# Two pairs of stages of a graph kernel made into one stage each: adjacency transposition with the first projection, and heads' output product with features and keys

## Chip, cores and metric

One Trainium2 chip (trn2), one core. The metric is the device time of one execution of the whole program in microseconds, the median of the runs. TensorE, VectorE, ScalarE and GpSimd (POOL) work in parallel and are ordered by semaphores; DMAs are issued from SyncE's queue (SP) and from POOL's.

## The reference, cut to what matters

Four graph layers follow each other on N = 2048 nodes with 512 features; each adds its result to x. The change touches the first layer's start and end and the second layer's start.

```
h = relu(layernorm(x))                                  # before every layer
# layer 0, 16 heads of 32
seq = h @ W_seq                                         # 2048 x 512, as 16 heads
score1, score2 = seq . a1, seq . a2                     # per head and node
attn = softmax(leaky_relu(score1[i] + score2[j]) where adj)
x = x + elu((attn @ seq) @ W_out + b_out)
# layer 1, two steps
R = (adj + I) / rowsum(adj + I)
Q, K = h @ W1, h @ W3;  logits = (Q @ W2) @ K.T         # then top-p attention
Z += (R @ Xf) @ U1[s] + (A @ Xa) @ U2[s]
```

Since the score of a head is a product of `seq` with a vector, it is also a product of `h` with a 512 x 32 matrix: W_seq times a block matrix that holds a1 and a2 of each head.

## The kernel before, in words

The program is a row of stages. Each is a function that opens `pr.stage()`, allocates its buffers and semaphores, and writes one instruction stream for each engine in a Block; at its end all engines meet, and the stage's semaphores are cleared. Nothing of one stage runs beside the next. All the stages of the change go over 16 tiles of 128 rows (NT = 16), with 512 columns as 4 blocks of 128 (KC = 4). The order of work on each engine is written by hand: `one_ahead` (L64) lets an engine prepare tile t+1 before it finishes tile t, `in_chunks` (L71) does the statistics of four tiles at once and then the tiles.

`transpose_adjacency` (L157): SP loads 128 x 2048 f32 rows into one of two `raw` buffers, each again after the cast of the tile before in it; VectorE sums the rows for the degree (L187) and casts to bf16 (L189); TensorE turns 16 blocks of 128 x 128 (L203); ScalarE copies them into the resident `adjT` (L212).

`heads_project` (L312), with `norm_and_turn` (L235) for layer norm and transposes: VectorE does statistics (L268), normalizes (L286) and cuts at zero (L288, relu); TensorE turns h (L298) in f32; ScalarE copies to `hT` (L305); TensorE multiplies by W_seq (L382); ScalarE copies out (L398); VectorE multiplies by a1 and a2 (L358) and sums per head (L365, L366); POOL stores `seq`. `heads_factors` (L408) and two passes of `heads_attend` follow. `heads_project` loads its weights behind the first chunk of x.

`heads_out` (L948): turn the heads' result (L997), copy (L1018), product with W_out (L1005), bias and elu on VectorE and ScalarE (L1039 to L1047, Exp at L1023), add x (L1050), store. `y` has two buffers, and L1039 waits for the store of the tile two before. SP loads `hid` in the same loop as pairs of x tiles.

`features_keys` (L1062): reads back x1, the same norm and turn, then keys and queries (L1148), the features h @ U1 for both steps (L1154, two PSUM buffers for each), the small product with W2 (L1158); ScalarE copies keys (L1169, L1170, L1178), splits off the high part (L1173), scales the base (L1176), middle part (L1180); VectorE adds and subtracts (L1128, L1129, L1132); POOL stores h, base and parts. Two `carry` stages (L223, their DMA at L231) write the keys to memory and read them back, since the resident adjacency lies in between. Then `top_attention` runs twice. In it a search for a threshold (`search`, with `single_out`, whose passes are L1701 and L1708) goes over 8 groups of 256 rows in all; groups in which a row is not settled repeat `single_out`, by a branch on the data; a third level halves 24 times.

`norm_project` (L1830), a later stage, is written straight, without loops, and computes its scores (8 heads) by TensorE: products of the turned weights with the blocks first (L1967), then per tile projection (L1987) and scores (L1989). `mlp_project` has both an Exp (L2262) and a Sqrt (L2302) on ScalarE.

The two loops that hold the order of VectorE and TensorE in the projection:

```
in_chunks(dve, 2, lambda q: f["dve_stats"](dve, q), lambda i, u: f["dve_norm"](dve, i, u, f["turn_done"]), score)
one_ahead(pe, lambda i, u: f["pe_turn"](pe, i, u), project)
```

Of the kernel before, what the change touches and what calls it, by code (L numbers as in the profile page):

```python
# [156 lines left out]
def transpose_adjacency(pr, c, adj):  # L157

    nc = pr.nc
    adjT, inv_deg = c["adjT"], c["inv_deg"]  # L160
    with pr.stage():
        raw = [pr.sb(f"raw{u}", [P, N]) for u in range(2)]
        cast = [pr.sb(f"cast{u}", [P, N], BF16) for u in range(2)]
        turned = [pr.ps(f"turned{u}", [P, NT, P], BF16) for u in range(2)]
        loaded = [pr.sem(f"loaded{u}") for u in range(2)]
        cast_done = pr.sem("cast_done")
        turn_done = pr.sem("turn_done")
        kept = pr.sem("kept")
        order = pr.sem("order_degree")
        block = pr.block()  # L170

        @block.sync
        def _(sp):
            for u in range(2):
                sp.dma_start(raw[u][:], adj[cols(u, P), :]).then_inc(loaded[u], 16)
            with sp.Fori(1, NT // 2) as i:
                for u in range(2):
                    sp.wait_ge(cast_done, 2 * i + u + 1)
                    sp.dma_start(raw[u][:], adj[cols(2 * i + u, P), :]).then_inc(loaded[u], 16)

        @block.vector
        def _(dve):
            dve.sem_inc(cast_done, 2)
            with dve.Fori(0, NT // 2) as i:
                for u in range(2):
                    dve.wait_ge(loaded[u], 16 * i + 16)
                    nc.vector.tensor_reduce(inv_deg[:, bass.ds(2 * i + u, 1)], raw[u][:], AX.X, ALU.add)  # L187
                    dve.wait_ge(turn_done, 2 * i + u + 1)
                    nc.vector.tensor_copy(cast[u][:], raw[u][:]).then_inc(cast_done, 1)  # L189
            link = Link(dve, order)  # L190
            dve.wait_ge(cast_done, NT + 2)
            link(nc.vector.tensor_scalar(inv_deg[:], inv_deg[:], 1.0, 1e-12, ALU.add, ALU.max))
            link(nc.vector.reciprocal(inv_deg[:], inv_deg[:]))

        @block.tensor
        def _(pe):
            pe.sem_inc(turn_done, 2)
            with pe.Fori(0, NT // 2) as i:
                for u in range(2):
                    pe.wait_ge(cast_done, 2 * i + u + 3)  # L200
                    pe.wait_ge(kept, 2 * i + u + 1)
                    for j in range(NT):
                        ins = nc.tensor.transpose(turned[u][:, j, :], cast[u][:, j * P:(j + 1) * P], c["id16"][:])  # L203
                    ins.then_inc(turn_done, 1)

        @block.scalar
        def _(act):
            act.sem_inc(kept, 2)
            with act.Fori(0, NT // 2) as i:
                for u in range(2):  # L210
                    act.wait_ge(turn_done, 2 * i + u + 3)
                    nc.scalar.copy(adjT[:, :, cols(2 * i + u, P)], turned[u][:]).then_inc(kept, 1)  # L212
# [8 lines left out]


def carry(pr, dst, src):  # L223

    with pr.stage():
        carried = pr.sem("carried_stored")
        block = pr.block()

        @block.sync
        def _(sp):  # L230
            sp.dma_start(dst, src).then_inc(carried, 16)  # L231
            sp.wait_ge(carried, 16)
# [77 lines left out]


def heads_project(pr, c, x_dram, w, a1, a2, seq_dram, scores, H, DH):  # L312


    nc = pr.nc
    with pr.stage():
        f = norm_and_turn(pr, c, x_dram)
        wsb = pr.sb("w", [P, KC, D])
        arow = pr.sb("arow", [P, 2, D])
        seq = [pr.sb(f"seq{u}", [P, D]) for u in range(2)]  # L320
        prod = [pr.sb(f"prod{v}", [P, H, DH]) for v in range(2)]
        proj = [pr.ps(f"proj{u}", [P, D]) for u in range(2)]
        w_loaded, a_loaded = pr.sem("w_loaded"), pr.sem("a_loaded")
        proj_done, seq_done, scored = pr.sem("proj_done"), pr.sem("seq_done"), pr.sem("scored")
        stored = [pr.sem(f"stored{u}") for u in range(2)]
        order = pr.sem("order_scores")
        block = pr.block()

        @block.sync
        def _(sp):  # L330
            def weights():
                sp.dma_start(wsb[:], w.rearrange("(k p) n -> p k n", p=P)).then_inc(w_loaded, 16)
                for v, a in enumerate((a1, a2)):
                    sp.dma_start(arow[:, v, :], a.broadcast_to([P, D])).then_inc(a_loaded, 16)

            f["load"](sp, weights)

        @block.gpsimd
        def _(pool):
            with pool.Fori(0, NT // 2) as i:  # L340
                for u in range(2):
                    pool.wait_ge(seq_done, 2 * i + u + 3)
                    pool.dma_start(seq_dram[cols(2 * i + u, P), :], seq[u][:]).then_inc(stored[u], 16)
            for u in range(2):
                pool.wait_ge(stored[u], 16 * (NT // 2))

        @block.vector
        def _(dve):
            dve.sem_inc(f["h_done"], 2)
            dve.sem_inc(scored, 2)  # L350

            def score(i, u):
                t = 2 * i + u
                dve.wait_ge(a_loaded, 32)
                dve.wait_ge(seq_done, t + 3)
                link = Link(dve, order, t * 3)
                for v in range(2):
                    ins = nc.vector.tensor_tensor(prod[v][:].rearrange("p h d -> p (h d)"), seq[u][:],  # L358
                                                  arow[:, v, :], ALU.mult)
                    if v == 0:  # L360
                        ins.then_inc(order, 1)
                        link.k += 1
                    else:
                        link(ins)
                nc.vector.tensor_reduce(scores[:, 0, t, :], prod[0][:], AX.X, ALU.add)  # L365
                link(nc.vector.tensor_reduce(scores[:, 1, t, :], prod[1][:], AX.X, ALU.add))  # L366
                dve.sem_inc(scored, 1)

            in_chunks(dve, 2, lambda q: f["dve_stats"](dve, q), lambda i, u: f["dve_norm"](dve, i, u, f["turn_done"]), score)

        @block.tensor
        def _(pe):
            pe.sem_inc(f["turn_done"], 2)
            pe.sem_inc(proj_done, 2)

            def project(i, u):
                t = 2 * i + u
                pe.wait_ge(w_loaded, 16)
# [569 lines left out]
def heads_out(pr, c, hid_dram, x_dram, out_dram, w, brow):  # L948

    nc = pr.nc  # L950
    with pr.stage():
# [27 lines left out]
        def _(pool):  # L979
# [4 lines left out]
            for u in range(2):  # L984
                pool.wait_ge(stored[u], 16 * (NT // 2))
# [1660 lines left out]
def build(nc, ins, out, stop=99):  # L2646
    pr = Program(nc)
    root = ExitStack()
    with root:
# [27 lines left out]
        with nc.sbuf_tensor("adjT", [P, NT, N], BF16) as adjT:  # L2677
# [6 lines left out]
            if stop == 0:  # L2684
                return
# [37 lines left out]
```

## Time and profile before

| | us |
|---|---|
| median of 3 runs | 3890.22 |
| the runs | 3885.02 to 3893.01 |
| the profiled execution's own time | 3890.57 |
| its span | 3888.7 |
| TensorE busy (weight loads beside it) | 3226.4 (2182.9) |
| VectorE busy | 2489.2 |
| ScalarE busy | 1452.3 |
| GpSimd busy | 497.8 |
| DMA | 305.42 MB, mean 79 GB/s |

The span runs from the first to the last instruction. Matmuls are pipelined, so a busy TensorE is not at its peak; an f32 product of 128 x 128 by 128 x 512 appears as two entries. Since stages end in barriers, the profile is read stretch by stretch: the boundaries used are the first instruction or DMA issue of each stage, at 2.86, 78.68, 181.37 (heads_factors), 870.73 (heads_out), 996.22 (features_keys), 1177.26 and 1181.49 (carry), 1186.62 (top_attention) and 2482.30 us (norm_project).

### The profile page before, as it was taken

The numbers are of one execution on the slowest core, as the hardware profiler recorded it, in microseconds if no ns is written. First come the engines' busy times: TensorE is split into PE (matmuls) and PEld (weight loads), VectorE is DVE, ScalarE is ACT, GpSimd is POOL, SyncE is SP. The second block draws the span as 40 slices with busy tenths as digits, with TensorE's granted clock in tenths as the row PEclk, the third lists the DMA queues.
The fourth block names the chain that finished last, engine by engine and source line by source line (L and its number), as shares of the span: only waits on it lengthen the run. The fifth ranks groups of instructions, "written<-read, shape, count | busy, mean of one in ns | idle before, by whom it ended". The sixth has DMA issues, their size and how long they took to land. (4 is left out here: it accounts for less than half of the span.)

```text
span 3888.7 us, 70809 instructions
## 1 busy us (share of the span) xinstructions
PE 3226.4 (83%) x27568; PEld 2182.9 (56%) x27568; DVE 2489.2 (64%) x3520; ACT 1452.3 (37%) x1961; POOL 497.8 (13%) x602
## 2 busy tenths in 40 slices
PE   3698989987696799997778995665958979999999
PEld 3378977973344544444546563335857856644444
DVE  6637973983335888713999997358988944223333
ACT  4238863961233223323232310127656634211111
POOL 0002000000122500102512121120111110000000
PEclk9899999998897899998899997787989989999999
DMA  6106110113325300003422220441010131111120
GB/s 221 56 22 222 54 27 33 43 41 121 137 89 179 117 22 17 22 17 106 157 89 92 92 87 33 188 162 39 30 33 26 31 124 66 56 72 57 61 71 30
DMA packets 165500, 305.42 MB, mean 79 GB/s; under 512 B 65128, under 2 KB 90600, under 8 KB 157800
## 3 DMA queue, kind: packets, MB, share of 16 engines
q1 hardware_dynamic: 138608, 215.78, 16.7%
q0 software_dynamic: 26768, 88.10, 5.9%
q8 instruction: 64, 1.05, 0.1%
q14 instruction: 60, 0.49, 0.0%
HBM read 205.07 MB, written 97.71 MB: 78 GB/s over the span
## 5 line engine op out<-in xcount | busy, mean ns | idle before, releaser
L1477 PE MATMUL o<-Xa,WT 128*128 128x512 f32 x1024 | 446.1, 594 | 0.0
L680 PE MATMUL acc<-R,M 128*128 x12288 | 397.5, 194 | 18.3 <-DVE M L630 15.7
L680 PEld LDWEIGHTS acc<-R,M 128*128 128x128 bf16 x12288 | 388.0, 98 | 31.7 <-issue 27.1
L1634 DVE SCALAR_TENSOR_TENSOR below<-E,th 128x2048 bf16<-128x2048 f32 x160 | 386.7, 2472 | 1.4
L1501 PE MATMUL zps<-XW,edges 128*128 128x256 bf16 x3072 | 347.7, 277 | 46.5 <-DMA edges<-tiles_dram 18.0
L892 PE MATMUL acc<-R,above 128*128 x2048 | 365.4, 250 | 24.9 <-DVE under L848 24.6
L696 ACT ACTIVATE M<-arow,fac 128x2048 bf16<-128x2048 f32 x192 | 365.4, 2000 | 10.1 <-DMA arow<-arow_dram 10.1
L892 PE MATMUL acc<-R,under 128*128 x2048 | 364.5, 249 | 0.0
L1501 PEld LDWEIGHTS zps<-XW,edges 128*128 128x128 bf16 x3072 | 304.2, 99 | 93.1 <-issue 47.6
L832 ACT ACTIVATE above<-arow,fac 128x1024 bf16<-128x1024 f32 x256 | 277.9, 1140 | 137.2 <-PE acc L892 127.6
L1477 PEld LDWEIGHTS o<-Xa,WT 128*128 128x128 f32 x1024 | 193.6, 191 | 240.2 <-issue 240.2
L630 DVE TENSOR_TENSOR M<-M,adjT 128x2048 bf16<-128x2048 bf16 x192 | 223.8, 1218 | 151.4 <-ACT M L696 149.2
L2505 PE MATMUL zps<-hT,qT 128*128 128x512 f32 x512 | 233.8, 601 | 7.8 <-DMA qT<-q_dram 5.3
L2525 PE MATMUL o<-V,eT 128*128 128x512 f32 x512 | 222.4, 592 | 0.0
L892 PEld LDWEIGHTS acc<-R,above 128*128 128x128 bf16 x2048 | 200.8, 98 | 33.8 <-issue 22.1
L892 PEld LDWEIGHTS acc<-R,under 128*128 128x128 bf16 x2048 | 200.1, 98 | 9.3
L552 PE MATMUL total<-R,adjT 128*128 x1536 | 184.5, 281 | 11.0 <-ACT R L533 10.6
L846 DVE TENSOR_TENSOR above<-above,adjT 128x2048 bf16<-128x2048 bf16 x128 | 178.8, 1397 | 18.4 <-ACT above L832 18.1
L2583 DVE SCALAR_TENSOR_TENSOR z<-zps,row,a 128x2048 f32<-128x2048 f32 x16 | 37.6, 2350 | 229.3 <-PE zps L2505 229.3
L1762 DVE MAX8 head<-E 128x8 f32<-128x2048 f32 x32 | 72.6, 2286 | 168.1 <-ACT E L1530 166.0
L552 PEld LDWEIGHTS total<-R,adjT 128*128 x1536 | 147.9, 96 | 47.8 <-issue 12.4
L848 DVE TENSOR_TENSOR under<-adjT,above 128x2048 bf16<-128x2048 bf16 x128 | 169.6, 1325 | 4.4
(335 smaller groups left out, 4907.5 us busy)
## 6 DMA issues: line engine op xcount, KB each, us to landing
edges<-tiles_dram SPq DMA_DIRECT2D x64, 512.0 KB, 3.7
arow<-arow_dram SPq DMA_DIRECT2D x24, 1024.0 KB, 4.9
raw<-in_adj SPq DMA_DIRECT2D x16, 1024.0 KB, 4.8
a<-in_adj SPq DMA_DIRECT2D x16, 1024.0 KB, 6.8
XW<-parts SPq DMA_DIRECT2D x16, 768.0 KB, 8.2
seq_dram<-seq POOLq DMA_DIRECT2D x32, 256.0 KB, 2.3
seq<-seq_dram SPq DMA_DIRECT2D x64, 128.0 KB, 2.2
tiles_dram<-adjT POOLq DMA_DIRECT2D x16, 512.0 KB, 9.1
```

Of the source, the lines that this page charges most:

```text
L552: nc.tensor.matmul(total[k][:].rearrange("p (h w) -> p h w", w=W), adjT[:, 4 * i + b, cols(HALF * half + k, P)], R5[:, 4 * i + b, p, :, 1, :],
L630: ins = nc.vector.tensor_tensor(M[j % NM][:], M[j % NM][:], adjT[:, j, :], ALU.min)
L680: ins = nc.tensor.matmul(acc[t // per][:, t % per].rearrange("p v w -> p (v w)"), M[m][:, t * P:(t + 1) * P], R[:, bass.ds(j, 1), p, cols( ...
L696: nc.scalar.activation(M[j % NM][:], arow[u][:], ACT.Relu, bias=fac[:, 5, j, bass.ds(h0 + h, 1)], scale=STEEP).then_inc(raw_done, 1)
L832: nc.scalar.activation(above[jp % NB][:, v, :], arow[h % 2][:, half * NH:(half + 1) * NH], ACT.Relu, bias=fac[:, 5, 2 * jp + v, h0 + h:h0 ...
L846: nc.vector.tensor_tensor(above[m][:], above[m][:], edge, ALU.min).then_inc(mask_done, 1)
L892: ins = nc.tensor.matmul(acc[k][:, v].rearrange("p q w -> p (q w)"), mask[j // 2 % NB][:, j % 2, k * P:(k + 1) * P], R[:, j, v, bass.ds(h, ...
L1477: ins = nc.tensor.matmul(o[:], WT[u % 2][:, j, :], Xa[:, j, :], start=(j == 0), stop=(j == NT - 1))
L1501: ins = nc.tensor.matmul(zps[:, b, 0:HALF_D], edges[b % 2][:, j, :], XW[:, j, p, :], start=(j + p == 0), stop=(j == NT - 1 and p == PARTS ...
L1634: ins = nc.vector.scalar_tensor_tensor(out=junk[u], in0=Ev[:, u, :], scalar=th[:, u:u + 1], in1=Ev[:, u, :], op0=ALU.is_ge, op1=ALU.mult, ...
L2505: ins = nc.tensor.matmul(zps[:, n * 512:(n + 1) * 512], qT[u][:, k, :], kT[:, k, n * 512:(n + 1) * 512], start=(k == 0), stop=(k == KC - 1))
L2525: ins = nc.tensor.matmul(o[:], eT[:, j, :], V[:, j, :], start=(j == 0), stop=(j == NT - 1))
```

## The change

`adjacency_project` takes the place of `transpose_adjacency` and `heads_project`, `out_features` that of `heads_out` and `features_keys`. Both are written straight, with the tiles of the two former stages interleaved on each engine. The layer's x1 and h are no longer read back; x1, h, base and parts are still stored. The scores of layer 0 come from TensorE, by a weight matrix that the kernel makes at the stage's start from two new inputs; relu moves into ScalarE's copy of the turned h there, while in `out_features` it stays on VectorE. `raw` has three buffers, x four; in `out_features` hid, x, y and h have four, while the PSUM tiles of the features have one each. The keys stay in SBUF, in `keys0`, for the whole program, so both `carry` stages go; the last attention's `zo` and `new` are laid into it. The helpers that are not shown (`spread`, `norm`, `cast_rows`, `root`, `copy_rows`, `elu`, `split`, `keys_and_high`, `rest_of` and their like) issue the instructions of the old stages, with constant waits. In `out_features` `exps` is Exp and `spread` is Sqrt on ScalarE; `rest_of` copies the second half of the keys and the middle part.

```diff
-def transpose_adjacency(pr, c, adj):
+def adjacency_project(pr, c, adj, x_dram, w, w_turned, a_blocks, seq_dram, scores, H, DH):
+    RAWS, RING = 3, 4
...
         @block.sync
+            load_x(0)
+            load_raw(0)
+            sp.dma_start(wts[:], w_turned.rearrange("(k p) n -> p k n", p=P)).then_inc(wt_loaded, 16)
+            sp.dma_start(blocks[:], a_blocks.rearrange("(k p) n -> p k n", p=P)).then_inc(wt_loaded, 16)
+            load_x(1)
+            load_raw(1)
+            sp.dma_start(wsb[:], w.rearrange("(k p) n -> p k n", p=P)).then_inc(w_loaded, 16)
+            load_x(2)
+            load_raw(2)
+            load_x(3)
+            for t in range(RAWS, NT):
+                sp.wait_ge(cast_done, t - RAWS + 1)
+                load_raw(t)
+                if t >= RING:
+                    sp.wait_ge(h_done, t - RING + 1)
+                    load_x(t)
...
         @block.vector
+            spread(0)
+            spread(1)
+            norm(0)
+            for t in range(NT):
+                cast_rows(t)
+                if t + 1 < NT:
+                    norm(t + 1)
+                if t + 2 < NT:
+                    spread(t + 2)
...
         @block.tensor
+            def scorers():
+                pe.wait_ge(wt_loaded, 32)
+                for m in range(KC):
+                    for k in range(KC):
+                        ins = nc.tensor.matmul(sc[:, m * 2 * H:(m + 1) * 2 * H], wts[:, k, m * P:(m + 1) * P], blocks[:, k, :],
+                                               start=(k == 0), stop=(k == KC - 1))
...
+            def project(t):
...
+                pe.wait_ge(hT_done, t + 1)
+                if t:
+                    pe.wait_ge(seq_done, t)
+                for k in range(KC):
+                    nc.tensor.matmul(sc[:, 0:2 * H], hT[t % 2][:, k, :], wa[:, k, :], start=(k == 0), stop=(k == KC - 1))
+                for k in range(KC):
+                    ins = nc.tensor.matmul(proj[t % 2][:], hT[t % 2][:, k, :], wsb[:, k, :], start=(k == 0), stop=(k == KC - 1))
...
+            scorers()
+            turn_h(0)
+            for t in range(NT):
+                turn_rows(t)
+                if t + 1 < NT:
+                    turn_h(t + 1)
+                project(t)
...
         @block.scalar
+                nc.scalar.activation(hT[t % 2][:], turned_h[:], ACT.Relu).then_inc(hT_done, 1)
...
+            root(0)
+            act.wait_ge(wa_done, 1)
+            nc.scalar.copy(wa[:].rearrange("p k n -> p (k n)"), sc[:, 0:KC * 2 * H]).then_inc(wa_out, 1)
+            root(1)
+            copy_h(0)
+            for t in range(NT):
+                copy_rows(t)
+                if t + 2 < NT:
+                    root(t + 2)
+                if t + 1 < NT:
+                    copy_h(t + 1)
+                copy_out(t)
...
-def carry(pr, dst, src):
-def heads_project(pr, c, x_dram, w, a1, a2, seq_dram, scores, H, DH):
-def heads_out(pr, c, hid_dram, x_dram, out_dram, w, brow):
-def features_keys(pr, c, x_dram, h_dram, keys, w1, w2, w3, u0, u1, parts_dram, base_dram):
+def out_features(pr, c, hid_dram, x_dram, out_dram, w, brow, h_dram, keys, w1, w2, w3, u0, u1, parts_dram, base_dram):
+    RING = 4
...
         @block.gpsimd
+            for t in range(-1, NT):
+                if t + 1 < NT:
+                    pool.wait_ge(y_done, t + 2)
+                    pool.dma_start(out_dram[cols(t + 1, P), :], y[(t + 1) % RING][:]).then_inc(y_stored[(t + 1) % RING], 16)
+                    pool.wait_ge(h_done, t + 2)
+                    pool.dma_start(h_dram[cols(t + 1, P), :], h[(t + 1) % RING][:]).then_inc(h_stored[(t + 1) % RING], 16)
+                if t >= 0:
...
         @block.tensor
+            def features(t):
+                u = t % 2
+                if t == 0:
+                    pe.wait_ge(w_loaded, 48)
+                    pe.wait_ge(u_loaded, 32)
+                else:
+                    pe.wait_ge(copied, t)
+                    pe.wait_ge(rest_done, t)
+                    pe.wait_ge(base_done, t)
+                pe.wait_ge(hT_done, t + 1)
...
+            turn_o(0)
+            turn_o(1)
+            product(0)
+            for t in range(NT):
+                if t + 2 < NT:
+                    turn_o(t + 2)
+                if t + 1 < NT:
+                    product(t + 1)
+                turn_h(t)
+                features(t)
...
         @block.scalar
+            copy_o(0)
+            copy_o(1)
+            exps(0)
+            spread(0)
+            for t in range(NT):
+                if t + 2 < NT:
+                    copy_o(t + 2)
+                copy_h(t)
+                if t + 1 < NT:
+                    exps(t + 1)
+                keys_and_high(t)
+                if t + 1 < NT:
+                    spread(t + 1)
+                rest_of(t)
...
         @block.vector
+            elu(0)
+            norm(0)
+            for t in range(NT):
+                if t + 1 < NT:
+                    elu(t + 1)
+                    norm(t + 1)
+                split(t)
...
 def top_attention(...
-            z, zo, new = ([pr.sb(f"{n}{u}", [P, D]) for u in range(2)] for n in ("z", "zo", "new"))
+            z = [pr.sb(f"z{u}", [P, D]) for u in range(2)]
+            zo, new = ([room[:, (2 * v + u) * D:(2 * v + u + 1) * D] for u in range(2)] for v in range(2))
...
 def layout(inputs):
-    ins["a01"] = np.tile(a["L0_gnn_a1"], 16).reshape(1, D)
-    ins["a02"] = np.tile(a["L0_gnn_a2"], 16).reshape(1, D)
+    ins["w0_turned"] = a["L0_gnn_W_seq"].T
+    ins["a0_blocks"] = head_blocks(np.tile(a["L0_gnn_a1"], (16, 1)), np.tile(a["L0_gnn_a2"], (16, 1)), 16)
```

## Rows read from the trace of the kernel before

**Rows 1.** Stretches: busy PE, PEld, DVE, ACT, POOL (count); clock, DMA share, GB/s.

```profile
2.86:78.68 75.82, 30.16 (x256) 25.97 (x256) 54.48 (x34) 40.11 (x24) 0.00 (x0) 1.00 0.61 221
78.68:181.37 102.69, 70.95 (x192) 32.95 (x192) 68.98 (x136) 20.42 (x38) 8.80 (x16) 0.92 0.28 97
...
870.73:996.22 125.49, 76.57 (x192) 34.60 (x192) 45.30 (x80) 17.87 (x32) 8.66 (x16) 0.83 0.32 111
996.22:1177.26 181.04, 144.86 (x480) 72.99 (x480) 58.81 (x120) 51.38 (x117) 34.44 (x64) 0.93 0.32 118
1177.26:1186.62 9.36, 0.00 (x0) 0.00 (x0) 0.00 (x0) 0.00 (x0) 0.00 (x0) 0.50 0.57 224
```

**Rows 2.** Groups by line, 0 to 1100 us: busy us, mean ns | idle before, releaser.

```profile
L187 DVE TENSOR_REDUCE inv_deg<-raw 128x2048 f32 x16 | 36.5, 2282 | 20.4 <-DMA raw<-in_adj 20.4
L203 PE MATMUL turned<-id,cast 128*128 128x128 bf16 x256 | 30.2, 311 | 46.3 <-DVE cast L189 46.3
...
L358 DVE TENSOR_TENSOR prod<-seq,arow 128x512 f32<-128x512 f32 x32 | 20.7, 687 | 12.4 <-ACT seq L398 12.4
...
L365 DVE TENSOR_REDUCE scores<-prod 128x512 f32 x12 | 8.2, 686 | 1.7 <-DVE prod L358 0.5
```

**Rows 3.** Who waited for whom, 870 to 1187 us: total us, times, longest.

```profile
DVE y L1039 <- DMA x<-y: 52.1, 14, 4.8
```

**Rows 4.** Timeline of features and keys: start us, us, engine line op, idle before.

```profile
1020.79 1.13 PE L1148 MATMUL kq<-hT,w 128*128 128x128 f32 x8 [0.76 <-ACT keys L1178]
...
1021.76 7.03 PE L1154 MATMUL p<-u,hT 128*128 128x512 f32 x16
...
1029.08 0.66 PE L298 MATMUL hturned<-id,h 128*128 128x128 f32 x4
...
1164.00 0.43 PE L1158 MATMUL qw<-qT,w 64*64 64x128 f32 x2
...
1168.57 1.07 POOL L1111 DMA_DIRECT2D parts<-parts  x2 [1.43 <-DVE parts L1132]
```

**Rows 5.** Timeline of norm_project, a later stage with its scores by TensorE.

```profile
2494.74 7.01 PE L1967 MATMUL sc<-blocks,wt 128*128 128x16 f32 x32 [24.45 <-DMA blocks<-in_a_blocks]
...
2516.43 3.60 PE L1987 MATMUL proj<-w,hT 128*128 128x512 f32 x8
...
2519.87 0.96 PE L1989 MATMUL sc<-wa,hT 128*128 128x16 f32 x8
```

**Rows 6.** Timeline of the first projection.

```profile
88.25 0.43 DVE L288 TENSOR_SCALAR h<-h 128x512 f32<-128x512 f32 x1
...
88.73 1.12 PE L298 MATMUL hturned<-id,h 128*128 128x128 f32 x4 [12.30 <-DVE h L288]
...
97.49 0.66 PE L298 MATMUL hturned<-id,h 128*128 128x128 f32 x4 [1.17 <-DVE h L288]
...
98.25 0.58 ACT L305 COPY hT<-hturned 128x512 f32<-128x512 f32 x1 [1.17 <-PE hturned L298]
...
175.98 0.58 ACT L398 COPY seq<-proj 128x512 f32<-128x512 f32 x1 [2.85 <-PE proj L382]
```

**Rows 7.** Timeline of the transposition, VectorE's first instruction.

```profile
7.84 2.29 DVE L187 TENSOR_REDUCE inv_deg<-raw 128x2048 f32 x1 [7.84 <-DMA raw<-in_adj]
```

**Rows 8.** Timeline of the heads' output product, start and a tile at full pace.

```profile
880.96 6.06 PE L1005 MATMUL prod<-w,hT 128*128 128x512 f32 x8
...
957.99 0.66 PE L997 MATMUL turned<-id,hid 128*128 128x128 f32 x4 [1.48 <-ACT hT L1018]
...
958.49 3.60 PE L1005 MATMUL prod<-w,hT 128*128 128x512 f32 x8
```

**Rows 9.** Timeline of ScalarE in mlp_project.

```profile
3207.89 1.28 ACT L2262 ACT_TABLE_LOAD   x1
3209.19 1.06 ACT L2262 ACTIVATE e<-low 128x1024 f32<-128x1024 f32 x1
```

**Rows 10.** Groups by line, VectorE, 1186 to 2482 us, both attentions.

```profile
L1708 DVE MAX8 top<-below 128x8 f32<-128x2048 f32 x52 | 119.1, 2290 | 1.9
```

More of the change, by code:

```diff
@@ L173, in _, with load_x @@
         def _(sp):
-            for u in range(2):
[L175 to L179, printed above, removed]
+            def load_x(t):
+                sp.dma_start(x[t % RING][:], x_dram[cols(t, P), :]).then_inc(x_loaded[t % RING], 16)
@@ L181, in _ @@
         @block.vector
         def _(dve):
[L183 to L190, printed above, removed]
@@ L196, in _ @@
         def _(pe):
[L197 to L204, printed above, removed]
+            def scorers():
[4 more added lines that the diff above has]
+                                               start=(k == 0), stop=(k == KC - 1))
+                ins.then_inc(wa_done, 1)
@@ new lines, in turn_rows, with turn_h @@
+            def turn_rows(t):
+                pe.wait_ge(cast_done, t + 1)
+                if t >= 2:
+                    pe.wait_ge(kept, t - 1)
+                for j in range(NT):
+                    ins = nc.tensor.transpose(turned_a[t % 2][:, j, :], cast[t % 2][:, j * P:(j + 1) * P], c["id16"][:])
+                ins.then_inc(turn_a_done, 1)
+            def turn_h(t):
+                pe.wait_ge(h_done, t + 1)
+                if t:
+                    pe.wait_ge(hT_done, t)
+                for k in range(KC):
+                    ins = nc.tensor.transpose(turned_h[:, k, :], h[t % 2][:, k * P:(k + 1) * P], c["id32"][:])
+                ins.then_inc(turn_h_done, 1)
@@ L206, in _, with root @@
+            scorers()
[5 more added lines that the diff above has]
+                project(t)
         @block.scalar
         def _(act):
[L208 to L212, printed above, removed]
+            def root(t):
+                act.wait_ge(mv_done, t + 1)
+                nc.scalar.activation(std[t % RING][:], mv[t % RING][:, 1:2], ACT.Sqrt, bias=c["eps"][:, 0:1]).then_inc(std_done, 1)
@@ L309, in norm_and_turn @@
     return f
-def heads_project(pr, c, x_dram, w, a1, a2, seq_dram, scores, H, DH):
[L315 to L378, printed above, removed]
-                pe.wait_ge(f["hT_done"], t + 3)
-                pe.wait_ge(seq_done, t + 1)
-                for k in range(KC):
-                    ins = nc.tensor.matmul(proj[u][:], f["hT"][u][:, k, :], wsb[:, k, :],
-                                           start=(k == 0), stop=(k == KC - 1))
-                ins.then_inc(proj_done, 1)
-            one_ahead(pe, lambda i, u: f["pe_turn"](pe, i, u), project)
-        @block.scalar
-        def _(act):
-            act.sem_inc(f["hT_done"], 2)
-            act.sem_inc(seq_done, 2)
-            def copy_out(i, u):
-                t = 2 * i + u
-                act.wait_ge(proj_done, t + 3)
-                act.wait_ge(scored, t + 1)
-                act.wait_ge(stored[u], 16 * i)
-                nc.scalar.copy(seq[u][:], proj[u][:]).then_inc(seq_done, 1)
-            in_chunks(act, 1, lambda q: f["act_std"](act, q), lambda i, u: f["act_hT"](act, i, u, proj_done), copy_out)
@@ L1186 @@
+            elu(0)
+            norm(0)
+            for t in range(NT):
+                if t + 1 < NT:
+                    elu(t + 1)
+                    norm(t + 1)
+                split(t)
 P_TOP = 0.9
```

442 lines of the change are left out of this document (238 added, 204 removed).

## The prediction

> **What bounds the kernel now.** I read first the stretches of the span by stage [rows 1]. Four stages and a pair of copies are touched: the transposition of the adjacency matrix (75.8 us), the first projection (102.7), the heads' output product (125.5), features and keys (181.0), and the two copies of the keys (9.4). Together they are 494.4 us of 3888.7. TensorE is busy in them for 30, 71, 77, 145 and 0 us: none of the first three is at its limit, the fourth nearly is. Then I asked per stage who waits. In the transposition VectorE idles 20.4 us for `raw` [rows 2]: two buffers, each reloaded only after its cast. In the projection VectorE is busy 69 us, of which scores (L358 twice, L365 and its twin L366) make 2.74 us of each of 16 tiles; they stand between the copy-out of one tile and the norm of the next [rows 2]. In the output product VectorE waits 52.1 us in 14 places for the store of `y`, of which there are two buffers [rows 3]. In features and keys the product pair of 7.03 us is followed at once by the next tile's transposes [rows 4], and TensorE hardly rests. The end of the program is far away from all this and nothing else runs beside these stages (each ends in a barrier), so what they get shorter, the span gets shorter.
>
> **Transposition with projection.** Per tile the joined stage has:
> - TensorE: 16 bf16 transposes, 4 f32 transposes, projection, and 4 new matmuls for the scores. Projection start to scores start is 2519.87 - 2516.43 = 3.44 us, the scores then hold the engine some 0.86 (0.96 busy with its tail; here 32 columns, not 16) [rows 5]. The f32 transposes took 1.12 us at 88.73 and 0.66 at 97.49 [rows 6]: the lower and the higher clock level (1.2 and 2.4 GHz), with 0.5 us to the next instruction at the higher. (The granted-clock column reads 1.00 in the first stage; I go by these durations.) The bf16 ones took 1.89 us a tile (30.2 us for all 256) [rows 2], where TensorE idled 46 of 76 us. The trace has none right behind dense matmuls. Bounds: 1.9 (no change) and 0.95 (half, as the two clock levels are to each other). I take 1.0, since behind 4.3 us of matmuls they are nearest to the f32 ones, which did speed up. Sum: 1.0 + 0.5 + 3.44 + 0.86 = 5.8 us; bounds 5.7 and 6.7.
> - VectorE: 54.5 / 16 = 3.4 for reduce and cast; of the projection's 69.0 / 16 = 4.3 the scores' 2.74 go, and relu's 0.43 [rows 6], which moves to ScalarE's copy at no cost. Left 1.1, and about 0.3 more as statistics come tile by tile: 4.8 us. It is covered by TensorE's 5.8; if that cover went (VectorE at 6), the stage would be 3 us longer.
> - ScalarE: 40.1 / 16 = 2.5 (with loop-head table loads that vanish) and 1.3, plus 0.17 for the scores: under 4. Its copy of scores and seq (0.8 us) must end before the next projection; 1.5 us of transposes stand between.
> - DMA: 16.8 MB of adjacency, 4.2 of x, 4.2 of stores, 2.1 of weights (one megabyte more than before): 27.3 MB in 120 us is 228 GB/s, against 221 GB/s at a share of 0.61 now, that is 362 at a share of 1 [rows 1] (estimate). SP passes these loads in the tiles' order; POOL's queue has only the seq stores. With three buffers a reload has two tiles' time: the 20.4 us go.
> - Start: VectorE began at 7.84 with 1 MB in [rows 7], so 2.1 us latency at 362 GB/s. Turned weights and blocks stand behind x0 and raw0, 2.4 MB: ready at 2.9 + 2.1 + 6.6 = 11.6. The 16 score-weight products take 7.0 [rows 5]: 18.6. Then at the lower level 1.1 + 1.9 + 1.1, and a projection half at either level 7: 30. A new wait: ScalarE takes root(1) only behind the copy of the score weights (18.7), so VectorE's norm(1) waits for it, and spread(2) and the cast of tile 1 behind that; cast at 24, wanted at 30: hidden.
> - Sum: 30 + 15 x 5.8 = 117, and 5.4 from the last copy-out to the next stage, as 175.98 to 181.37 now [rows 1, 6]: 122.4. Against 181.4: **-59 us**.
>
> **Output product with features and keys.** TensorE per tile, start to start at the higher level: transposes of `hid` 0.50 [rows 8], product 3.44 as above; transposes of `h` and copy, exposed since the keys' product needs them at once, 0.76 + 0.58 + 0.06 = 1.40 [rows 6]; keys 0.97, features and the small product behind them 7.32 [rows 4]. Sum 13.6 us. With PSUM buffers of features no longer doubled, features(t) wait for VectorE's reads of tile t-1; between lie 5.3 us of other TensorE work.
> - The order is the risk. With 0.4 to 0.7 us an instruction of 512 columns (0.43 at 88.25, 0.69 of L358), VectorE does elu(t+1), norm(t+1), split(t), ScalarE exps(t+1), keys_and_high(t), spread(t+1), rest_of(t). From the start of iteration t: product(t+1) ends 4.0; VectorE's sum and minimum 5.2; ScalarE (copy of h until 5.3), a table load 1.3 and exp 0.6: 7.2; VectorE's four instructions 9.8; ScalarE after p1 (9.8) two copies 11.1, table load and root 12.7; VectorE's norm 14.0, rest 14.7, base 15.4. h(t+1) is needed at 13.6 + 3.9 = 17.5, base at 18.9. Slack 3.5 us each, so nothing is exposed.
> - The table loads are new: Exp and Sqrt alternate 16 times, 32 loads of 1.28. The nearest rows are those at 3207.89, where the exp starts 1.30 after its load [rows 9]. ScalarE then has 1.1 + 3.2 + 2.6 = 6.9 of 13.6 us. Cover gone, they would cost 41 us. The Trainium skill (ScalarE: Activation LUTs, What ACT_TABLE_LOAD costs) puts a drain of about 1.4 us to each load, 2.66 a switch; by that h(t+1) would be ready at 16.8, still before 17.5, and the sum would stay. These rows show no drain.
> - VectorE has (45.3 + 58.8) / 16 = 6.5 us, DMA 1.7 MB a tile in 13.6 us; POOL issues 5 stores a tile, 0.54 each, in an order in which parts(t-1) stand behind y and h of t: a four-deep ring for y and h keeps them off. The 52 us of waits go.
> - Start: first product 10.2 us after the stage's start, as now, 6.1 at the lower level [rows 8]: 16.3; elu and norm chain 8.5 to 9; transposes: first keys product at 25.5. TensorE idled 4 us before it, so 2.3 for the lower level: tile 0 ends at 36. Thirteen tiles of 13.6, one of 13.1 (no tile 16 to turn), the last 9.8: 236. Tail: now 4.6 from last qw to the parts' issue, then 8.7 [rows 1, 4]; the high part is split earlier, so 3.0 + 8.7 = 11.7. End at 248 after 870.7, where 1186.6 - 870.7 = 315.9 now, both copies of keys included (their 9.4 us are gone with certainty). **-68 us**.
> - The last attention's buffers in the room of the old keys move no work: 0. Longer straight-line code: norm_project is written so and its TensorE shows no fetch gap in [rows 5]; 0, at most a few us.
>
> **Sum.** The profiled execution took 3890.57, 0.35 over the median of the runs, 3890.22. 3890.6 - 59 - 68 = 3763.
>
> **Rivals.**
> - A, forecast: TensorE sets both joined stages. 3763, own range 3745 to 3778. Chance 0.60.
> - B: the order of waits, not TensorE, sets the second joined stage. For it: three handoffs a tile between VectorE and ScalarE, each with one instruction late, eat 3.5 us; against: all terms above are start to start. 1 to 2.5 us a tile more is 16 to 40 us: 3779 to 3803. Chance 0.20.
> - C: bf16 transposes stay at 1.9 us, or raw loads share the queues with x and the stores badly, period 6.7: +14, 3777. Against: the f32 rows. Chance 0.13.
> - D: TensorE stays at the lower level in both, since transposes and waits break up its work. Place: all PE instructions there; price 15 x 5 = 75 and 16 x 12 = 192 us, together 267; it decides from 127 / 267, about half of the tiles at the lower level. Time 4030. For: the output product stage, with gaps of 3 us, shows a clock of 0.83 [rows 1]; against: features and keys, with gaps of 0.7, stayed at the higher level for its 7.03 us rows, and gaps here are no longer. The Trainium skill (TensorE: Matmul & The Clock Gate, PE-mode transpose) says transposes don't raise the clock as matmuls do; by that the first joined stage, with 1.5 of 5.8 us in them, is nearer to this rival. The trace has f32 transposes at the higher duration right behind matmuls [rows 6]. Chance 0.02.
> - E: rounding of the scores changes which groups of top_attention repeat their search. 13 single_out rounds ran, 52 / 4 [rows 10]; one more or less is 8 passes of 2.3 and some 4 us of small ones, 23 us. A new third level (24 halvings of 4 passes) would cost some 240 and end at 4000; it needs a row with more than 8 values left. Chance 0.04 for 3740 or 3786, 0.01 for the last.
>
> **Numbers.** Faster A, B, C and most of E (0.965), within 0.2% (7.8 us, what a measurement of this kernel tells from no change) 0.005, slower D and E's last (0.03). Range: A with its bounds (DMA start 5 us quicker, period 5.7, h chain hidden better: 3740) and B up to two us a tile: 3738 to 3798.
>
> **What would show it.** Right: bf16 transposes near 1.0 us a tile; last projection near 116; the next stage at 122; features' first rows 13.6 apart, idle only before the keys' product (`hT`); 32 table loads of 1.28 with no PE wait on `h`; no `keys_dram`. Wrong: PE idle before `turned_h` released by VectorE's `h` (B), bf16 transposes of 1.9 or DVE idle on `raw` (C), matmul pairs of 1.06 us (D), L1701's successor not x52 (E).

## The result and the profile after

The changed kernel takes **3755.97 us** (median of 4 runs, 3753.49 to 3756.53) against 3890.16 (4 runs); ratio 0.9656, 95% interval 0.9644 to 0.9668. The forecast was 3763, with a range of 3738 to 3798. The profiled execution took 3756.53 us, its span is 3754.8.

The stretches by stage come first, as in [rows 1]; the columns are the same.

```profile
2.86:119.50 116.64, 99.60 (x608) 66.61 (x609) 77.15 (x99) 53.51 (x83) 10.23 (x16) 0.99 0.65 235
119.50:811.61 692.11, 622.50 (x14000) 551.97 (x14000) 491.65 (x487) 456.56 (x374) 19.88 (x18) 0.95 0.20 61
811.61:1057.25 245.64, 211.41 (x672) 105.15 (x672) 107.91 (x208) 112.85 (x192) 43.10 (x80) 0.94 0.36 127
1057.25:3754.80 2697.55, 2278.07 (x12448) 1462.88 (x12448) 1769.41 (x2663) 865.76 (x1377) 423.82 (x477) 0.93 0.21 74
```

The first joined stage ends at 119.50 where the second old stage ended at 181.37: -61.9 us. The second takes 245.6 where its old parts and the two copies of the keys took 316.1: -70.4. (Its end is taken here at the first instruction of the next stage, 1057.25, so the old end is 1186.80, 0.2 us behind the boundary of [rows 1], which is a DMA issue.) The heads' stages between, whose code is the same, took 692.1 against 689.4, and all behind 2697.6 against 2701.9; the profiles of the experiments have 690 to 695 and 2696 to 2706 there, so these 2.7 and 4.4 us are put down to neither part of the change. The sum is 133.9 us.

A tile of the first joined stage (timeline, TensorE's rows and the ones that feed it; start, duration, idle before):

```profile
48.85 1.06 PE L271 MATMUL turned_a<-id,cast 128*128 128x128 bf16 x16
49.74 0.61 PE L279 MATMUL turned_h<-id,h 128*128 128x128 f32 x4
50.18 0.98 PE L290 MATMUL sc<-wa,hT 128*128 128x32 f32 x8
51.00 3.68 PE L292 MATMUL proj<-w,hT 128*128 128x512 f32 x8
...
52.12 0.33 SPq L190 DMA_DIRECT2D raw<-in_adj  x1
52.49 0.43 SPq L187 DMA_DIRECT2D x<-in_x  x1
...
54.51 1.06 PE L271 MATMUL turned_a<-id,cast 128*128 128x128 bf16 x16
54.64 0.70 DVE L222 BATCH_NORM_STATS2 stats<-x 128x6 f32<-128x512 f32 x1 [1.46 <-DMA x<-in_x]
```

From transpose to transpose it is 5.66 us with no idle on TensorE: it sets the pace. The 16 bf16 transposes take 1.06 us where they took 1.89 [rows 2]. But VectorE waits for x, whose load SP issues behind a megabyte of adj. By the groups of the whole stage that is 25.3 us, 11.5 of them for the first two loads at the start:

```profile
L222 DVE BATCH_NORM_STATS2 stats<-x 128x6 f32<-128x512 f32 x16 | 11.1, 692 | 25.3 <-DMA x<-in_x 25.3
```

A tile of the second joined stage, from transpose of h to the next transpose of `hid` (timeline; PE, ScalarE and VectorE):

```profile
887.93 0.60 PE L1085 MATMUL turned_h<-id,h 128*128 128x128 f32 x4
...
888.56 0.58 ACT L1141 COPY hT<-turned_h 128x512 f32<-128x512 f32 x1 [2.42 <-PE turned_h L1085]
...
889.16 1.28 ACT L1131 ACT_TABLE_LOAD   x1
...
889.29 1.13 PE L1099 MATMUL kq<-hT,w 128*128 128x128 f32 x8 [0.77 <-ACT hT L1141]
890.26 7.03 PE L1103 MATMUL p<-u,hT 128*128 128x512 f32 x16
890.46 0.63 ACT L1131 ACTIVATE e<-low 128x512 f32<-128x512 f32 x1
...
895.09 1.28 ACT L1135 ACT_TABLE_LOAD   x1
896.38 0.29 ACT L1135 ACTIVATE std<-mv,eps 128x1 f32<-128x1 f32 x1
...
897.56 0.43 DVE L1214 TENSOR_SCALAR h<-h 128x512 f32<-128x512 f32 x1
897.58 0.66 PE L1067 MATMUL turned_o<-id,hid 128*128 128x128 f32 x4
```

TensorE's only idle moment is 0.77 us for hT, the transposed h that ScalarE copies. The next h is ready at 897.99; its transpose starts one period of 13.58 after 887.93, at 901.51: the slack is the 3.5 us forecast. An activation starts 0.01 to 0.02 us behind the end of its table load.

### The profile page after: what moved, and what is told of

It reads as the page before. It is cut to its first block and busy times, and to the rows that moved or that the text cites. A ratio compares the mean times of both kernels' runs of the same rounds, so it can differ in the third digit from the quotient of the medians.

```text
span 3754.8 us, 69880 instructions
## 1 busy us (share of the span) xinstructions
PE 3211.6 (86%) x27728; PEld 2186.6 (58%) x27728; DVE 2446.1 (65%) x3456; ACT 1488.7 (40%) x2024; POOL 498.6 (13%) x602
```

## The experiments

The kernel before was run again beside each group of experiments: its medians are 3890.7 us for e1 to e4, 3888.7 for e5 to e8 and 3887.5 for e9 to e12. A difference of medians across groups is therefore uncertain by some 3 us; the ratios are against the group's own runs of before.

**Each pair alone.** Nothing but the one pair is joined; e1 keeps the carries, e2 has the keys in SBUF.

```diff
-            transpose_adjacency(pr, c, ins["adj"])
-            heads_layer(heads_attend, lambda scores: heads_project(
+            heads_layer(heads_attend, lambda scores: adjacency_project(
```

> Only the transpose and the first projection are joined; the heads' output product, the features stage and both carries are those of before. Theory (the gains are read stage by stage and add up): the second stage again starts near 119.5 us in its span, the time is 3890 - 62 = 3828 us, and the 2.7 us that the stages between them gave back in the changed kernel are there again if they belong to this part (3831). Rival (the parts help each other, for example through the room in SBUF or the clock carried from stage to stage): the time is away from 3828 by more than 6 us, and this run and the one of the second pair alone do not add up to the 134 us of the whole change.

3827.08 us, ratio 0.9834 (0.9818 to 0.9851): -63.6 against its own runs of before.

> Only the heads' output product and the features are joined, with the keys kept in SBUF; transpose and first projection are those of before, scores by VectorE. Theory: the joined stage takes 245 us against 315.9 (with the carries), and the time is 3890 - 70 = 3820 us, or 3816 if the 4 us that the stages behind it got shorter belong to this part. Rival: part of the 70 us came from the first part, through the clock at the stage's start; then the joined stage takes 250 us or more.

3816.79 us, ratio 0.9810 (0.9793 to 0.9826): -73.9. The joined stages take 116.9 and 243.4 us in the two profiles. The sum is 137.5, the whole change 134.2, each median being uncertain by some 3: the parts add up within that, and neither is seen to help the other.

**The scores back on VectorE**, in the joined first stage; TensorE's score weights and score products, and their loads, are left out.

```diff
-                for k in range(KC):
-                    nc.tensor.matmul(sc[:, 0:2 * H], hT[t % 2][:, k, :], wa[:, k, :], start=(k == 0), stop=(k == KC - 1))
...
+                for v in range(2):
+                    nc.vector.tensor_tensor(prod[v][:].rearrange("p h d -> p (h d)"), seq[t % 2][:],
+                                            arow[:, v, :], ALU.mult).then_inc(order_sc, 1)
...
+                nc.vector.tensor_reduce(scores[:, 0, t, :], prod[0][:], AX.X, ALU.add).then_inc(scored, 1)
```

> The changed kernel with the scores of the joined first stage computed by VectorE again (two products and two sums of 128x512 a tile), no scorers and no product with them on TensorE. Theory: VectorE has 5.1 + 4 x 0.69 = 7.8 us a tile and becomes the bound over TensorE's 5.2, so the stage takes 16 x 7.8 + 14 of start and 5 of end = 140 to 148 us instead of 116.6, and the time is 3780 to 3788 us: the move of the scores is worth 24 to 32 us of the 62, only because the stages are joined. Rival: the loads bound the stage (235 GB/s in it), and then TensorE's 5.66 us were not the period's cause: the time stays within 8 us of 3756.

3773.00 us, ratio 0.9700 (0.9684 to 0.9717): 17 us more than the changed kernel. Two tiles of the timeline:

```profile
64.22 1.22 DVE L241 CAST cast<-raw 128x2048 bf16<-128x2048 f32 x1
...
65.50 1.07 PE L280 MATMUL turned_a<-id,cast 128*128 128x128 bf16 x16 [0.71 <-DVE cast L241]
...
71.53 1.22 DVE L241 CAST cast<-raw 128x2048 bf16<-128x2048 f32 x1
...
72.80 1.07 PE L280 MATMUL turned_a<-id,cast 128*128 128x128 bf16 x16 [2.36 <-DVE cast L241]
```

The period is 7.3 us and TensorE waits for the cast: VectorE is the bound, as the theory says. The sizes miss: the stage is 129.9 us long, not 140 to 148. Of the 14 us that are missing to the middle of that, 8 are the period, 7.3 and not 7.8; the rest is the start, 14 us put where VectorE begins its first sum over adj some 7.5 us into the stage. So the move of the scores is worth 13 us by the stage and 17 by the medians, with the 7 us of making the score weights already paid.

**The old stages with more buffers**, nothing joined.

```diff
-        raw = [pr.sb(f"raw{u}", [P, N]) for u in range(2)]
+        raw = [pr.sb(f"raw{u}", [P, N]) for u in range(3)]
...
+        y = [pr.sb(f"y{u}", [P, D]) for u in range(4)]
```

> The kernel of before, nothing joined, with three buffers for the rows of adj in the transpose (two before) and four for y in the heads' output product (two before). It asks what the two waits of the old profile were worth without any joining. Theory of the prediction (a reload has two tiles' time; four y buffers let the store go): the 20.4 us of waits on adj fall to under 6, the transpose takes 60 to 64 us instead of 75.8; the 52.1 us of waits on y go, and the output product takes 92 to 102 us instead of 125.5 (TensorE's 76.6 and the start): time 3845 to 3855. Rival: the loads set the rate and the waits only change their name; each stage stays within 5 us of what it was.

3839.15 us, ratio 0.9866 (0.9850 to 0.9883). The two stages by the windows view:

```profile
2.86:65.60 62.74, 30.17 (x256) 26.00 (x256) 53.77 (x34) 40.11 (x25) 0.00 (x0) 1.00 0.74 267
...
859.52:941.32 81.80, 64.80 (x192) 31.81 (x192) 45.31 (x80) 17.88 (x33) 8.66 (x16) 0.90 0.49 170
```

Against [rows 1] the transposition is 13.1 us shorter and the output product 43.7. The product beats even my range of 92 to 102 us for its stage: TensorE's clock, 0.83 before, is 0.90 without the gaps, and its busy time falls from 76.6 to 64.8 us. What stays of the transposition's waits is one of 7.8 us, the first load. The two stages give 56.8 us and the medians 51.5; in this profile the heads' stages and all behind are 6 us longer than in that of before, with unchanged code. So some 52 of the change's 134 us were to be had by buffers alone.

**Smaller rings in the joined stages.**

```diff
-    RAWS, RING = 3, 4
+    RAWS, RING = 2, 4
...
-        hid, x, y, h = ([pr.sb(f"{n}{u}", [P, D]) for u in range(RING)] for n in ("hid", "x", "y", "h"))
+        hid, x = ([pr.sb(f"{n}{u}", [P, D]) for u in range(RING)] for n in ("hid", "x"))
+        y, h = ([pr.sb(f"{n}{u}", [P, D]) for u in range(2)] for n in ("y", "h"))
```

> The changed kernel with two buffers for adj rows (three) in the joined first stage, and two buffers each for y and h (four) in the joined second. It asks whether the additional buffers or the longer tile of the joined stages ended the old waits of 20.4 and 52.1 us. Theory: the longer tile did. A reload issued at the end of the cast lands in 4.7 us and is wanted 5.7 + 5.7 - 3.5 = 7.9 us later; a store has 27 us. First stage within 3 us of 116.6, second within 2 of 245.5, time 3753 to 3760. Rival: loads of x and adj share the queues so that a reload takes 8 us or more, and then each such tile waits: first stage 125 us or more.

3805.34 us, ratio 0.9788 (0.9772 to 0.9804), 49 us more than the changed kernel. The windows of its two joined stages, then two of the waits of the first (total us, times, longest):

```profile
2.86:169.49 166.63, 122.84 (x608) 80.93 (x609) 77.16 (x98) 53.96 (x83) 9.58 (x16) 0.84 0.46 165
859.56:1103.49 243.93, 209.62 (x672) 103.95 (x672) 107.91 (x208) 112.94 (x191) 43.26 (x80) 0.95 0.35 127
```

```profile
DVE stats L221 <- DMA x<-in_x: 76.5, 14, 7.7
...
PE turned_a L270 <- DVE cast L238: 29.8, 9, 6.7
```

The second stage does not mind (243.9): with tiles of 13.6 us a ring of two is enough there, and the ring of four did not end the wait for stores. The first is 50 us longer. The theory misses it; the rival has its size (125 us or more) and not its cause, since the wait is not on adj but on x. My sum had looked at the adj reload alone. SP issues x(t) behind adj(t), which with two buffers waits for the cast of t-2, and VectorE wants x(t) right behind that cast. Not all of the 50 us are waiting: TensorE waits 29.8 us for casts, against 2.9 in the changed kernel, and it is busy 122.8 us instead of 99.6 for the same work, at a clock of 0.84 instead of 0.99.

**Two adj buffers, x a turn ahead in SP's queue.** The diff is against the changed kernel; `RAWS` is 2 here as well, and the second stage has the changed kernel's rings.

```diff
             for t in range(RAWS, NT):
+                if t >= 3 and t + 1 < NT:
+                    sp.wait_ge(h_done, t + 1 - RING + 1)
+                    load_x(t + 1)
                 sp.wait_ge(cast_done, t - RAWS + 1)
                 load_raw(t)
-                if t >= RING:
-                    sp.wait_ge(h_done, t - RING + 1)
-                    load_x(t)
```

> The joined first stage with two buffers for adj rows, as in the run with small rings, but with x's loads a turn ahead of adj's; the rest is the changed kernel. The run with small rings made that stage 50 us longer. Theory: with two buffers the turn's wait on the cast comes one tile later, and x, queued behind it, is asked for at the moment at which it is wanted; the place of x in the queue made the 50 us, not the missing buffer. So this run's stage is within 3 us of the changed kernel's 116.6, time 3752 to 3760. Rival (adj itself comes too late with two buffers, 1 MB under a loaded queue takes over 8 us): the stage stays over 130 us and the waits are on adj.

3753.47 us, ratio 0.9655 (0.9640 to 0.9670):

```profile
2.86:116.06 113.20, 99.22 (x608) 66.74 (x609) 77.25 (x99) 53.32 (x83) 18.52 (x16) 0.99 0.66 242
```

All 50 us are back with two adj buffers. That settles it: the place of x in the queue cost them, in waits and in the clock, and the third adj buffer of the change only buys time for x.

**x ahead with three buffers**, the same edit.

> The changed kernel with the loads of x in the joined first stage issued ahead of the adj rows of the same turn and a tile earlier. Theory: VectorE's 25.3 us of waits for x come from the order of the queue (x behind 1 MB of adj), they fall under 8 us, and TensorE's two idle moments of 1.0 and 2.3 us in the stage go: the stage ends 2 to 4 us earlier (116 instead of 119.5), the time is 3752 to 3755 us. Rival: 235 GB/s is what this stage's loads give, so the wait moves from x to adj and the stage stays within 1 us.

3754.30 us, ratio 0.9659 (0.9643 to 0.9675); the stage takes 114.3 us and VectorE waits for x only at its start. But so it does in the profiles of e1, e6, e10 and e11, whose SP order is the changed kernel's; these four stages take 116.9, 118.0, 114.0 and 114.4. The time lies in the expected range, but the edit is not shown to be the reason: with three buffers the load is just in time, and late, of these profiles, in the changed kernel's alone, for a reason that stays open. What separates the others is mostly when the clock rises: from the bf16 transposes of the first tile to those of the second it is 7.5 us in e5 and 9.6 in e6, whose first projection takes 5.60 us instead of 3.68.

**The hT wait covered.**

```diff
-                if t + 2 < NT:
-                    turn_o(t + 2)
                 if t + 1 < NT:
                     product(t + 1)
                 turn_h(t)
+                if t + 2 < NT:
+                    turn_o(t + 2)
                 features(t)
```

ScalarE's copy_o(t + 2) moves behind copy_h(t) and exps(t + 1).

> The changed kernel with the joined second stage's order on TensorE changed from (transpose of the next heads' tile, next product, transpose of h, features) to (next product, transpose of h, transpose of the next heads' tile, features), ScalarE's copies in the same order. Theory: TensorE's 0.77 us wait for hT in every tile is ScalarE's copy of it, which nothing covers; the 0.5 us transpose now lies over it, the period falls from 13.6 to 13.1 and the stage from 245.5 to 237 to 239 us, time 3748 to 3750. Rival (ScalarE's hand-offs set the stage): the copies come later by the same amount, and the stage stays within 2 us of 245.

3748.89 us, ratio 0.9640 (0.9624 to 0.9657). The stage and a tile's wait:

```profile
812.25:1051.27 239.02, 210.35 (x672) 104.90 (x672) 107.92 (x208) 112.71 (x192) 43.11 (x80) 0.95 0.36 130
```

```profile
885.92 0.60 PE L1067 MATMUL turned_o<-id,hid 128*128 128x128 f32 x4
...
886.85 1.13 PE L1099 MATMUL kq<-hT,w 128*128 128x128 f32 x8 [0.33 <-ACT hT L1141]
```

0.77 became 0.33, the period 13.58 became 13.19, and the stage 239.0 us. Fifteen periods make 5.9 us of it; with the old order the stage takes 245.6 us in the changed kernel and 243.4 in e2, so the edit is worth 4 to 7 us. TensorE's order was the bound, not the hand-offs.

**The clock held up at both starts**, by products of zeros on TensorE while it waits for its first loads: 26 in the first stage, as below, and 6 and 9 ahead of and behind the first transpose of the second.

```diff
+            for _ in range(26):
+                nc.tensor.matmul(proj[1][:], c["zero16"][:, 0:P], c["zero16"][:], start=True, stop=True)
             scorers()
```

> The changed kernel with products of zeros on TensorE while it waits for its first loads: 26 ahead of the first stage's scorers, 6 and 9 ahead of and behind the joined second stage's first transpose; their results are overwritten. Theory: both starts are long because TensorE comes to them at the lower clock; the scorers take 3.5 instead of 7.0 us and the first bf16 transposes 1.06 instead of 1.91, so the first stage ends 4 to 5 us earlier; the first product of the second stage takes 3.6 instead of 5.1 us and that stage is 2 to 3 us shorter. Time 3748 to 3751. Rival: the first stage's start waits for loads and VectorE (cast of the first rows), and what the transposes gain is waited for again: under 2 us in all.

3753.82 us, ratio 0.9652 (0.9636 to 0.9668): no gain that can be told, where 3748 to 3751 was expected. The scorers, the products that make the score weights, take 3.76 us instead of 7.04, as expected, and the second stage's first product 3.60 instead of 5.11. Then (windows, the clock is the third column from the end):

```profile
15.00:18.00 3.00, 1.93 (x16) 1.53 (x16) 2.95 (x4) 1.05 (x3) 0.00 (x0) 0.61 1.09 434
18.00:21.00 3.00, 3.00 (x22) 3.00 (x21) 2.85 (x3) 1.69 (x1) 0.00 (x0) 0.50 1.00 415
21.00:24.00 3.00, 3.00 (x7) 1.64 (x7) 2.93 (x7) 0.86 (x3) 0.00 (x0) 0.50 0.81 300
24.00:27.00 3.00, 3.00 (x6) 1.15 (x5) 3.00 (x2) 0.00 (x0) 0.00 (x0) 0.69 0.91 367
```

The level falls to 0.50 for about 10 us (2.3 us of the first window, the next two whole, 1.9 of the last), right where the first projection runs (5.86 us instead of 3.68). The low stretch was not removed, it was moved behind the score weights. The same happens in the second stage, where the first pair of features products takes 9.02 us (8.44 in the changed kernel, 7.03 at the higher level).

**More table loads**, two and four a tile, ahead of the square root in the second stage. Below is the run with four; the one with two has `range(1)`.

```diff
+                    for v in range(2):
+                        nc.scalar.activation(idle[:, 2 * v:2 * v + 1], c["eps"][:, 0:1], ACT.Sqrt)
+                        nc.scalar.activation(idle[:, 2 * v + 1:2 * v + 2], c["eps"][:, 0:1], ACT.Exp)
                     spread(t + 1)
```

> The changed kernel with one more square root and one more exponential of a single column on ScalarE ahead of every tile's square root in the joined second stage: two more table loads a tile, 3.05 us later for std and all behind it. The table loads are the cover that the prediction named. Theory (ScalarE and VectorE have slack there): h has 3.5 us of slack and takes no part; ScalarE's own queue has 1.9 and lets hT's copy go 1.2 us late a tile, so the stage takes 10 to 20 us more, 3766 to 3776 us. Rival (the hand-offs of VectorE and ScalarE set the period already): all of 15 x 3.05 = 46 us shows, 3802 us.

3765.34 us, ratio 0.9684 (0.9669 to 0.9699): +9.4 us, just under the theory's range; the stage takes 255.6, 10.0 us more. A tile's wait for hT, then the queue of ScalarE and the next transpose of h:

```profile
889.10 1.13 PE L1099 MATMUL kq<-hT,w 128*128 128x128 f32 x8 [1.25 <-ACT hT L1141]
...
894.89 1.28 ACT L1177 ACT_TABLE_LOAD   x1
896.18 0.20 ACT L1177 ACTIVATE idle<-eps 128x1 f32<-128x1 f32 x1
896.39 1.28 ACT L1178 ACT_TABLE_LOAD   x1
...
897.69 0.20 ACT L1178 ACTIVATE idle<-eps 128x1 f32<-128x1 f32 x1
...
897.89 1.28 ACT L1135 ACT_TABLE_LOAD   x1
...
901.31 0.60 PE L1085 MATMUL turned_h<-id,h 128*128 128x128 f32 x4
```

3.00 us are added to the chain of h, and its transpose starts with no idle time: the slack took them. What shows is hT's copy, 1.25 us of wait instead of 0.77, and the last tile, where nothing covers h and TensorE waits 3.40 us for it. Rival B needed 46 us.

> As the run with two more table loads a tile, with four: 6.1 us later. Theory: the slack is used up, h comes 2.6 us late and hT's copy, behind the late sums on ScalarE, 4.2 us: 15 x 4.2 = 63 us more than the changed kernel, 3811 to 3823 us, and the step from two to four costs the whole 3.05 us a tile. Rival: 15 x 6.1 = 92 us, 3848 us.

3842.97 us, ratio 0.9884 (0.9869 to 0.9899): +87 us, more than the theory's 55 to 67 and nearer to the rival's 92. The slack is gone, as the theory says, but the size is off; by the time alone the rival would stand, and it falls by e10. The windows view and a tile:

```profile
812.42:1143.51 331.09, 246.45 (x672) 123.70 (x672) 106.56 (x208) 200.69 (x312) 45.19 (x80) 0.84 0.27 94
```

```profile
906.99 0.75 PE L1085 MATMUL turned_h<-id,h 128*128 128x128 f32 x4 [2.38 <-DVE h L1217]
...
909.30 2.04 PE L1099 MATMUL kq<-hT,w 128*128 128x128 f32 x8 [1.56 <-ACT hT L1141]
...
911.14 8.58 PE L1103 MATMUL p<-u,hT 128*128 128x512 f32 x16
```

Two waits of 2.38 and 1.56 us make 3.2 more than the 0.77 of the changed kernel; in the whole stage TensorE is idle 50 us longer. The rest is the clock: 0.84 in the stage, kq 2.04 us instead of 1.13 and the features pair 8.58 here instead of 7.03. TensorE is busy 35 us longer for the same work. Past the slack the extra loads cost the wait and, in every tile from the second on, the clock as well.

**Both orders together.**

> The changed kernel with both better orders: x's loads ahead of adj's in the first joined stage, transpose of h ahead of the next heads' transpose in the second. Theory: they lie in different stages and add up: 2 us and 6.6 us, 3745 to 3749 us. Rival: the runs of the two alone were within the scatter of a median, and the time is 3751 us or more.

3747.81 us (3743.67 to 3749.23), ratio 0.9638 (0.9625 to 0.9651). The second stage takes 238.7 us; the first, with 116.2, shows nothing of its edit, its first projection being late to the higher level (5.52 us). Against the changed kernel (3755.97) it is 8 us, though the two intervals against before just overlap; what is solid in it is the second stage's period, shorter in two profiles. It beats both kernels, and e6 alone holds nearly all of it.

## Why the prediction was right, and where it was not

- **First joined stage, 59 us forecast, 61.9 measured.** Period 5.8 forecast, 5.66 measured. Start to start the terms are 0.89 for the bf16 transposes (1.0 forecast), 0.44 for the f32 ones (0.5), 0.82 for the scores (0.86) and 3.51 for the projection (3.44). The start was the mis-sized term: tile 0 ends at 26.2, not 30, as the clock rose at about 21.6, before the first projection. It gave 3.8 us and the period 2.1; some 3.2 went back in the middle of the stage, 2.9 of them as TensorE's waits for casts that came late behind x. That the clock rose so early is luck: in e1 the first projection runs mostly at the lower level (5.72 us) and tile 0 ends at 29.7, as forecast.
- **"With three buffers a reload has two tiles' time: the 20.4 us go."** This step failed in its reason. 7.8 of the 20.4 us are the first load and stay; the third buffer isn't what the joined stage needs (e9); and I passed over the queue with "SP passes these loads in the tiles' order" without asking when x is wanted. VectorE's wait for x was 25.3 us, about 11.5 of it at the start. With one buffer fewer the same order costs 50 us (e8).
- **Second joined stage, 68 forecast, 70.4 measured.** Period 13.6 forecast, 13.58 measured, and h's slack 3.5 as worked out; ScalarE's copy of hT was the tighter one, which e10 showed and the working did not have. Tile 0 ends 31.6 us after the start, not 36; the last tile takes 11.4 to its last small product, not 9.8 (the clock falls in it: kq 2.05, features 7.82); the end takes 12.3, not 11.7.
- **"The 52 us of waits go."** They go, but the reason given, the ring of four, is not what ends them: a ring of two does in the joined stage (e8). And 43.7 us of the stage's gain were there without joining (e4).
- **Table loads.** Forecast hidden, and hidden: 31 loads of 1.28, with no wait of TensorE on h between the first tile and the last. In e10 two loads and two small activations take 3.00 us from start to start. The Trainium skill (ScalarE: Activation LUTs, What ACT_TABLE_LOAD costs) adds a drain of about 1.4 us to each load. By that figure the four instructions of e10 would take 5.7 us, an estimate from the page; the trace differs.
- **Rival B** (hand-offs set the stage) falls with e10 and e6. **C** falls with 1.06 us a tile, and of its shared queues 2.9 us of TensorE's time are left in the changed kernel. **D** (lower clock) did not come; the loss it describes shows in e11, where TensorE waits 3.9 us in a tile, and in e8. The Trainium skill (TensorE: Matmul & The Clock Gate, PE-mode transpose) says that the higher level doesn't engage for transposes. The trace differs: in a loop with 1.3 of 5.66 us in transposes, 16 bf16 transposes behind matmuls take 1.06 us, against 1.91 in the first tile. **E**: the group of top_attention that [rows 10] shows is x52 again, the same rounds.
- **The rest.** The carries' 9.4 us went with their stage.

## What to carry to other kernels

Before joining stages, see what their waits are: here some 52 of 134 us fell to a third buffer for adj and four for y. When loads share a queue, ask of each when it is issued and when it is wanted, and look first at a small one that stands behind a big one. And price a chain by its slack: here 3.0 us of extra work a tile cost 10 us in the stage (e10), and 6 us cost 85, of which 50 were waits and 35 the lower clock (e11).

## What the hardware showed that I had not expected

- Products of zeros ahead of the real work raised the level early, and it fell again for some 10 us at about 15.7 us, where the score weights end. TensorE had been busy for 2.76 us of the window from 9 to 12 and for all of that from 12 to 15, and during the fall it was busy 1.93 of 3 us and then all of the time (e7). Why it came just there is open.
- The moment at which the clock rises in the first stage differs between profiles of the same code: within the transposes of h at 21.3 in the changed kernel, within the first projection, some 28 us into the span, in e1. From the first tile's bf16 transposes to the second's it is 6.6 us in the one and 9.7 in the other, so it is worth some 3 us of the stage's end.
- In a stage with waits of 3.9 us in a tile of some 18.5 us the level fell in every tile from the second on, 0.84 in the mean (e11); with one of 0.77 in 13.6 us (the changed kernel) or 1.25 in 14.1 (e10) it stays at 0.94.
